# Token tower: where TensorE does the two halves of the previous pass's output projection

**Profiler page.** How to read it: one execution, slowest core, us unless ns; L and a number is a source line. 1 busy time by engine, 2 the same in 40 slices (tenths; PEclk the granted TensorE clock), 3 DMA queues, 4 the chain that set the end, 5 groups by cost and what they waited for, 6 DMA issues and landing times.

```text
span 1487.2 us, 14064 instructions
## 1 busy us (share of the span) xinstructions
PE 1186.9 (80%) x4110; PEld 555.1 (37%) x4136; DVE 1303.2 (88%) x1403; ACT 984.0 (66%) x1684; POOL 1153.2 (78%) x604
## 2 busy tenths in 40 slices
PE   4776697778877797777747787799998999899876
PEld 1322234233333343332423432344444544354343
DVE  2898989989989899898999899998789878978887
ACT  4776676767866768667457766766675567457556
POOL 6779889798897988979866365598679767978823
PEclk9799999999999999999989899899999999999978
DMA  5421122120211112112300122100000000010001
GB/s 78 159 75 71 31 87 71 69 91 30 96 61 59 69 51 104 50 33 85 114 22 22 43 85 64 43 22 0 1 1 1 1 1 1 0 33 10 1 1 43
DMA packets 22846, 69.85 MB, mean 47 GB/s; under 512 B 4297, under 2 KB 8465, under 8 KB 18577
## 3 DMA queue, kind: packets, MB, share of 16 engines
q1 hardware_dynamic: 22000, 67.38, 13.2%
q0 software_dynamic: 768, 1.57, 0.9%
HBM read 67.11 MB, written 1.84 MB: 46 GB/s over the span
## 4 chain that ended last, share of the span: by engine, by line
PE 29%; DVE 24%; issue 16%; POOL 15%; ACT 9%; POOLq 4%; DVEq 2%; ACTq 1%; DMA 0%
PE ps L1683 5%; POOL dbu L519 4%; DVE hs L1189 4%; DVE decay L1189 4%; DVE arena L1194 3%; PE ps L1814 3%; POOL dbu L478 2%; POOL arena L486 2%; PE ps L1815 2%; PE ps L1818 2%; PE ps L1817 2%; PE ps L1816 2%; PE ps L1689 2%; PE ps L1715 2%; POOLq L466 2%
## 5 line engine op out<-in xcount | busy, mean ns | idle before, releaser
L684 ACT ACTIVATE ps<-delta,tok_par 128x512 f32<-128x512 f32 x384 | 256.6, 685 | 170.2 <-DVE decay L1189 104.8
L519 POOL TENSOR_TENSOR dbu<-xdt,decay 128x512 f32<-128x512 f32 x192 | 251.0, 1320 | 90.6 <-ACT decay L963 89.5
L478 POOL TENSOR_TENSOR dbu<-xdt,arena 128x1536 f32<-128x1536 f32 x85 | 300.3, 3533 | 0.2 <-issue 0.2
L1683 PE MATMUL ps<-arena,ident 128*128 128x512 f32 x512 | 252.4, 616 | 7.1 <-DVE arena L1194 7.0
L1398 DVE TENSOR_TENSOR_SCAN hs<-ps,dbu 128x512 f32<-128x512 f32 x192 | 228.0, 1209 | 9.2 <-ACT ps L955 6.7
L963 ACT ACTIVATE decay<-ps,rmax 128x512 f32<-128x512 f32 x192 | 130.8, 682 | 99.3 <-PE ps L1818 94.6
L955 ACT ACTIVATE ps<-delta,mix_par 128x512 f32<-128x512 f32 x192 | 131.8, 686 | 72.1 <-DVE hs L1398 68.3
L1189 DVE TENSOR_TENSOR_SCAN decay<-ps,dbu 128x512 f32<-128x512 f32 x129 | 149.0, 1203 | 12.0 <-ACT ps L684 9.8
L1189 DVE TENSOR_TENSOR_SCAN hs<-ps,dbu 128x512 f32<-128x512 f32 x129 | 148.4, 1203 | 5.0 <-ACT ps L684 4.1
L1677 PE MATMUL ps<-arena 128*128 128x512 bf16 x102 | 42.5, 417 | 133.6 <-DVE arena L1194 133.1
L478 POOL TENSOR_TENSOR decay<-xdt,arena 128x1536 f32<-128x1536 f32 x42 | 147.6, 3515 | 0.0
(11 more groups left out here) (306 smaller groups left out, 2800.7 us busy)
## 6 DMA issues: line engine op xcount, KB each, us to landing
arena<-b_scratch SPq DMA_DIRECT2D x32, 1024.0 KB, 4.8
wstage<-in_mix_pieces SPq DMA_DIRECT2D x35, 384.0 KB, 3.2
arena<-in_mix_pieces SPq DMA_DIRECT2D x10, 768.0 KB, 4.4
wstage<-in_mix_pieces SPq DMA_DIRECT2D x6, 768.0 KB, 4.4
out<-h SPq DMA_DIRECT2D x4, 384.0 KB, 2.6
arena<-in_L_tok_in_proj_w SPq DMA_DIRECT2D x2, 576.0 KB, 6.1
xdt<-in_mix_pieces SPq DMA_DIRECT2D x1, 768.0 KB, 6.2
arena<-in_ffn_in SPq DMA_DIRECT2D x1, 768.0 KB, 5.4
```

What stands on the lines that cost most here:

```text
L478: g.tensor_tensor(dbu_slot(i), xdt_t, row.to_broadcast([P, NC, T]), ALU.mult).then_inc(s("dbu_done"), 1)
L519: g.tensor_tensor(dbu[:, u % 2, c, :], xdt_m[:, c, :], b_m[:, c, :], ALU.mult).then_inc(s("m_dbu_done"), 1)
L684: A(bank(decay_bank(n, c)), delta2[:, it % 2, c, :], ACT.Exp, scale=A_tok[:, it // SEQS, c, n:n + 1]).then_inc(s("decay_ready"), 1)
L1683: last = mm(bank(c), ident[:, :], prod[:, n % 2, c, :], start=False, stop=n == NS - 1)
```

**Timings so far.**

| | before |
|---|---|
| time, median of 3 runs | 1488.98 us |
| the profiled execution: time, span | 1489.02 us, 1487.2 us |
| VectorE busy | 1303.2 us (88%) |
| TensorE busy | 1186.9 us (80%) |
| GpSimd busy | 1153.2 us (78%) |
| ScalarE busy | 984.0 us (66%) |
| TensorE's granted clock, mean | 0.927 |

**Computes.**

```python
def _mamba_block(x, in_proj_w, conv_w, conv_b, x_proj_w, dt_proj_w, dt_proj_b, A_log, D, out_proj_w):
    xr, res = jnp.split(x @ in_proj_w, 2, axis=-1)          # 192 -> 2 x 384
    xr = jax.nn.silu(causal_conv(xr))                       # 4 taps
    dt, Bm, Cm = jnp.split(xr @ x_proj_w, ...)              # 16 states
    delta = jax.nn.softplus(dt @ dt_proj_w + dt_proj_b)
    y = _selective_scan(xr, delta, A, Bm, Cm, D)            # sum over 16 states of h * C
    return y * jax.nn.silu(res) @ out_proj_w                # the output projection, 384 -> 192
for i in range(2):
    x = x + _mamba_block(_rmsnorm(x, norm_w[i]), ...)
```

**Change tried.** In passes 1 to 6 the halves of the previous pass's output projection are done behind `sum_head` and `sum_tail` of states 12 and 13; before, they stood ahead of the sums of states 13 and 14. VectorE adds them in states 13 and 14 in place of 14 and 15. Pass 7 keeps its order (states 0 and 1, ahead of the sums).

```diff
         def out_states(it):
 
-            return (13, 14) if it < ITS - 1 else (0, 1)
+            return (12, 13) if it < ITS - 1 else (0, 1)
...
                     elif it + 1 < ITS:
                         spread_c(it + 1, 0)
-                    if it >= 1 and n in out_states(it):
+                    if it == ITS - 1 and n in out_states(it):
                         out_half(it - 1, n - out_states(it)[0])
                     if it + 1 < ITS:
                         prepare(it + 1, n)
...
                     sum_head(it, n)
                     if n >= 1:
                         sum_tail(it, n - 1)
+                    if 1 <= it < ITS - 1 and n in out_states(it):
+                        out_half(it - 1, n - out_states(it)[0])
                 if it + 2 < ITS:
                     turn_for_tower(it + 2, 0)
                 sum_tail(it, NS - 1)
```

**Predicted.** VectorE was taken to carry the path, so at most its 0.87 us waits go (5.2 us); with new stalls for half 1, -3 to +4 us over six passes. Forecast: no change, 1489.5 us, range 1482 to 1497.

**After the run.** New time over old: 1.007, so slower.

The changed kernel takes 1502.82 us (median of 11 runs, 1498.61 to 1507.04); the kernel before, in 11 runs, takes 1496.71 us (1488.1 to 1498.44). The ratio is 1.007, with a 95% interval of 1.0051 to 1.0089: slower by some 8 to 13 us by that interval, while the two medians are 6.1 us apart. The three runs told of ahead of the prediction are among the 11 of the kernel before; single executions of that kernel lie near 1489 us or between 1494 and 1498 us, so the ratio with its interval is what counts. The profiled executions (1489.02 us before, 1502.21 us after) are 13.2 us apart, at the upper end of that.

What follows compares the result with a forecast made beforehand.

Steps and rivals of the forecast that it cites:

- Half 0 moves into the idle stretch: TensorE before the product of state 13: half 0 fills 7.80 us of idle time, up to 3.5 us off its queue.
- The 0.87 us wait for the decay of state 15 would go: VectorE at the end of a tower pass: its one wait, for ScalarE, goes; at most 6 x 0.87 = 5.2 us.
- VectorE then stalls 0.4 to 1.6 us in place of 0.87 us: -0.5 to +0.7 us a pass: End of a pass: VectorE wants half 1 near 619.1, TensorE has it near 619.5 to 620.7; -3 to +4 us over six.
- the stall for half 1: VectorE after the product of state 14, waiting for TensorE's half 1 behind the sums of 13: 0.4 to 1.6 us.
- the worst case of the forecast: VectorE's stall at the end of a pass if half 1 is ready near 620.7: 1.6 us, +0.7 us a pass.
- the slow case: TensorE behind the idle stretch: first matmuls stay as slow as half 0 was (3.50 against 2.11 us), half 1 ready near 620.7.
- may absorb some of it: GpSimd, busy nearly throughout and waiting only 0.70 us for the tail's sum after the pass turns, may absorb some stall; unsized.
- The strongest way to the other side: Stall for half 1 delays the gate and next pass's first sums 3 us in six passes: 1507 us; slower by over 1%: 0.08.
- A misread order: TensorE at the end of a pass: half 0, the sums of states 13 and 14, then half 1 in 2.11 us.

**Why the prediction was wrong.**

The change does the two halves of the previous pass's output projection on TensorE one state earlier, behind the sums of states 12 and 13, and VectorE adds each half to h one state earlier too. The forecast was no change, 1489.5 us in a range of 1482 to 1497; the kernel takes 1502.82 us, 1.007 times the time before (1.0051 to 1.0089). Part of the gap was there before the change: the forecast started from a median of three runs, 1488.98 us, which is 1496.71 us over 11 runs, so 7.7 of the 13.3 us between forecast and time are the starting value.

- **The main cause.** VectorE, which carries the path at the end of a pass, waits for half 1. It wants it right behind the product of state 14, and TensorE does it behind the sums of state 13, which come right after an idle stretch. In the profile of the kernel after, the add waits 11.7 us in six passes; it waited for nothing before. With VectorE's add alone put back one state later the kernel took 1489.2 us, ratio 0.9973; with the add left early and half 1 moved ahead of the sums of state 13 it took 1491.44 us, ratio 0.9998. Either takes the loss away, and in both the second, smaller part of it, told of below, is gone too. It takes the order and TensorE's low clock together: with half 0 done three times over, which shortens the idle stretch to 1.95 us, the sums of state 13 took 1.88 us in four of the six passes, and the add waited less than 0.1 us; in the other two they took some 3.5 us, and it waited 1.77 us.
- **Half 0 moves into the idle stretch.** Right as to its room: half 0 runs in 2.11 us inside it, and 5.85 us of idle time are left of 7.80 us. But the slow matmuls behind the idle stretch, which had been half 0 (3.50 us in the kernel before), are now the sums of state 13, ahead of half 1.
- **The 0.87 us wait for the decay of state 15 would go.** Right: VectorE's waits of that kind fall from 14.4 to 9.0 us, by 5.4 us against 5.2 us in the forecast; another group of waits for a decay rose by 1.1 us.
- **"VectorE then stalls 0.4 to 1.6 us in place of 0.87 us: -0.5 to +0.7 us a pass".** This is the step that failed. The mechanism was right, the term, the stall for half 1, was too small. The stalls are 1.6 us in some passes and 2.3 us in others, 1.95 us in the mean: the worst case of the forecast was about the best that occurred. The main sums of state 13 were priced at 1.9 us, with some 1.2 us on top in the slow case; they took 3.2 to 3.6 us, and the tail's sum up to 1.43 us in place of 1.0 us. TensorE was at the lower of its two clock levels, 1.2 GHz, for most of that stretch (granted clock 0.50 from 523.4 to 525.4 us in one pass, and from 621 to 625 us in the next). The end of a pass grew by 1.06 us (6.35 us in six), not by -0.5 to +0.7 us; 1.95 less 0.87 us makes 1.08 us.
- **GpSimd "may absorb some of it".** No sign of it: the next stretch of the pass is 72.75 us where TensorE's projection is as fast as before (3.92 us against 4.03 us), against 72.85 us, and the end of a pass grew by as much as VectorE's waits.
- **What was not forecast.** In every other pass the projection of B and C in the middle of the next pass takes 5.27 us in place of some 4.0 us, since TensorE stays at 1.2 GHz there for longer (granted clock 0.50 in its third and fourth us, against 0.91 in the pass behind it), and VectorE waits 1.9 us in place of 0.7 us for ScalarE's copy of its result: 2.0 us in all. Together with 6.35 us that is 8.4 us, within the 8 to 13 us of the ratio's interval. Whether more is lost elsewhere isn't shown: the code behind the tower, unchanged, took 675.5 us from the last gate to the end in the profile after and 670.2 us in that before, but also 674.3 us in a kernel with half 1 and its add put back in their old places, which isn't slower (1491.8 us, ratio 0.9987).
- **The strongest way to the other side** was named rightly, a stall for half 1 that pushes the gate back; it was priced at 3 us a pass, and a pass lost 1.06 us at its end.
- **A misread order.** The forecast lists half 1 behind the sums of state 14; in the kernel before it ran ahead of them, at 620.73 us, and they began at 622.68 us. Its sum does not use this.

The Trainium skill (PSUM — Partial Sum Buffer, section "Engine vs sequencer instructions") has matmuls start and complete in program order. The trace agrees: half 1's operands were ready when half 0 had been added at 523.42 us, and its matmuls begin at 527.33 us, behind the last sum in the queue.

Why the clock's falls come where they do in each pass was not settled. Filling the idle stretch with two more copies of half 0 left 1.95 us of it; there the clock held in four passes and fell in two, and it fell at other places of the pass instead (ratio 1.0042).

**What to carry to other kernels.**

When work moves ahead in one engine's queue, check when its reader asks for it: moving producer and consumer by one step each does not keep their distance if the producer lands behind other work. Where a trace shows the first matmuls behind an idle stretch of TensorE slow in every pass, price whatever comes first there after the change at the slow rate (here 3.2 to 3.6 us in place of 1.88 us), not between the slow and the fast. And take a gain at one place of a periodic pipeline only with the whole period: with half 0 moved and half 1 left in its old place, the end of a pass got 1.05 us shorter and the rest of it 0.90 us longer.

**What the runs showed of the hardware.**

With half 0 done three times over, the granted clock of TensorE fell behind an idle stretch of 1.95 us in one pass (0.57 from 520 to 524 us), and held through one of 1.94 us in another (1.00 from 423 to 430 us); ahead of both it had done 36 matmuls in 6.01 us. In the changed kernel it differs from pass to pass: the same projection of B and C, with the same 5.3 us of idle time ahead of it, took 3.92 us in one pass and 5.27 us in the next. The sums of state 13 (four matmuls of 512 columns) took 1.88 us at 2.4 GHz and up to 3.62 us at 1.2 GHz.

The Trainium skill (TensorE: Matmul & The Clock Gate, section "What's actually happening") names the same two levels, 1.2 and 2.4 GHz, for the idle and the busy array. The runs agree as to the levels: stretches of several us stand at 0.50 (574.2 to 576.2 us in the changed kernel) or at 1.00 (423 to 430 us with half 0 done three times over).
